# Delta-rule attention: key squares summed by ScalarE in PSUM, keys turned in the slot of their convolution

**Profile.** How to read it: one execution, slowest core, us unless ns; L and a number is a source line. 1 busy time by engine, 2 the same in 40 slices (tenths; PEclk the granted TensorE clock), 3 DMA queues, 4 the chain that set the end, 5 groups by cost and what they waited for, 6 DMA issues and landing times. The chain is left out here.

```text
span 3079.0 us, 51602 instructions
## 1 busy us (share of the span) xinstructions
PE 2656.9 (86%) x18582; PEld 1854.0 (60%) x18590; DVE 1964.5 (64%) x3979; ACT 1364.2 (44%) x2571; POOL 1518.4 (49%) x3383
## 2 busy tenths in 40 slices
PE   5677856369999999999999999999999999997597
PEld 2444344247767677676777777777676777676242
DVE  5355454256777777777777777777777777763413
ACT  5233132235545555555455555554555555443111
POOL 0111022065666666656666666666666656663000
PEclk9678978579999999999999999999999999999799
DMA  1011000111111111111111111111112111110000
GB/s 50 24 36 36 0 29 13 38 35 49 46 39 45 39 51 58 59 46 39 46 39 49 52 53 59 39 46 39 49 35 68 49 51 46 39 46 8 28 0 28
DMA packets 113748, 123.03 MB, mean 40 GB/s; under 512 B 75744, under 2 KB 93024, under 8 KB 104800
## 3 DMA queue, kind: packets, MB, share of 16 engines
q1 hardware_dynamic: 113504, 119.83, 12.5%
HBM read 101.20 MB, written 2.88 MB: 34 GB/s over the span
## 5 line engine op out<-in xcount | busy, mean ns | idle before, releaser
L1131 PE MATMUL psum<-x,d_w 128*128 128x512 f32 x1024 | 501.4, 614 | 52.6 <-DVE d_cv L1539 24.9
L1084 POOL TENSOR_TENSOR d_inv<-d_inv,d_prod 128x126 f32<-128x126 f32 (+22 forms) x992 | 364.4, 367 | 77.7
L1080 POOL TENSOR_TENSOR d_prod<-d_inv,d_blk 128x126 f32<-128x126 f32 (+22 forms) x992 | 349.4, 352 | 77.5 <-DVE d_blk L1637 2.3
L1396 ACT ACTIVATE d_Und<-psum,d_sc 128x128 f32<-128x128 f32 x448 | 139.8, 364 | 478.4 <-PE psum L1181 478.4
L1131 PEld LDWEIGHTS psum<-x,d_w 128*128 128x128 f32 x1024 | 187.5, 196 | 208.9 <-issue 153.4
L1140 PE MATMUL psum<-d_wz,x 128*128 128x256 f32 x1024 | 271.2, 387 | 3.7 <-DVE d_V L1568 0.2
L1539 DVE SCALAR_TENSOR_TENSOR d_cv<-psum,d_taps,d_cv 128x1023 f32<-128x1023 f32 (+2 forms) x192 | 243.5, 1268 | 20.3 <-ACT d_cv L1410 19.0
L1583 DVE SCALAR_TENSOR_TENSOR d_rest<-psum,d_mine,d_V 128x128 f32<-128x128 f32 x448 | 135.8, 345 | 174.6 <-PE psum L1240 174.4
L1171 PE MATMUL psum<-d_yq,d_wo 128*128 128x512 f32 x520 | 244.4, 603 | 0.8 <-ACT d_yq L1382 0.8
L1595 DVE SCALAR_TENSOR_TENSOR d_S<-d_S,d_mine,psum 128x128 f32<-128x128 f32 x384 | 115.4, 342 | 177.3 <-PE psum L1195 177.3
L1388 ACT ACTIVATE d_z<-psum 128x256 f32<-128x256 f32 x256 | 98.2, 383 | 267.9 <-PE psum L1140 267.9
(11 more groups left out here) (299 smaller groups left out, 5986.5 us busy)
## 6 DMA issues: line engine op xcount, KB each, us to landing
d_G<-rows SPq DMA_DIRECT2D x32, 1024.0 KB, 5.4
d_qe<-rows SPq DMA_DIRECT2D x32, 1024.0 KB, 4.7
d_w<-in_w_heads SPq DMA_DIRECT2D x17, 512.0 KB, 3.3
d_inv<-seed SPq DMA_DIRECT2D x32, 256.0 KB, 2.6
d_TT<-d_TTc SPq DMA_DIRECT2D x128, 64.0 KB, 2.3
m_bx<-m_xbc SPq DMA_DIRECT2D x16, 256.0 KB, 2.7
d_wz<-in_w_gates SPq DMA_DIRECT2D x16, 256.0 KB, 3.0
d_wo<-in_w_out SPq DMA_DIRECT2D x16, 256.0 KB, 2.6
```

The lines of the kernel that those rows point to most:

```text
L1080: pool.tensor_tensor(prod, T[:, 0:m, j:j + 1].to_broadcast([P, m, w]), mid(A[:, j, j + 1:], m), ALU.mult).then_inc(solve_step, 1)
L1084: pool.tensor_tensor(T[:, 0:m, j + 1:], T[:, 0:m, j + 1:], prod, ALU.add).then_inc(solve_step, 1)
L1131: mm = pe.matmul(wide[:, j * W:(j + 1) * W], t.w[:, kt, w * P:(w + 1) * P], x[:, kt, b * L + j * W:b * L + (j + 1) * W], start=kt == 0, st ...
L1396: ins = act.activation(t.Und[:, c % 2, r * P:(r + 1) * P], banks[3][:, r * P:(r + 1) * P], ACT.Copy, scale=sc(b)[:, 2, c, r:r + 1])
```

**Starting point.**

| | before |
|---|---|
| time, median of 3 (lowest, highest) | 3081.18 us (3080.58, 3081.77) |
| profiled execution: time, span | 3080.78 us, 3079.0 us |
| mean granted TensorE clock | 0.941 |
| PE busy | 2656.9 us (86%) |
| DVE busy | 1964.5 us (64%) |
| ACT busy | 1364.2 us (44%) |
| POOL busy | 1518.4 us (49%) |

**Computes.**

```python
# 2 batch rows of 1024 tokens, 16 key heads, 32 value heads, 128 wide
mixed = jax.nn.silu(conv).transpose(0, 2, 1)        # conv of 4 taps over time
q, k, v = jnp.split(mixed, [KEY_DIM, 2 * KEY_DIM], axis=-1)
q = q * lax.rsqrt((q * q).sum(-1, keepdims=True) + 1e-6)
k = k * lax.rsqrt((k * k).sum(-1, keepdims=True) + 1e-6)
...
def chunk_step(st, j):
    v_new = vc - jnp.einsum('BHLA,BHAU->BHLU', kcd, st)
    inter = jnp.exp(gc)[..., None] * jnp.einsum('BHLA,BHAU->BHLU', qc, st)
    out_c = inter + jnp.einsum('BHLM,BHMU->BHLU', intra, v_new)
    k_dec = kc * jnp.exp(gc[:, :, -1:] - gc)[..., None]
    st = st * jnp.exp(gc[:, :, -1])[..., None, None] + jnp.einsum('BHMA,BHMU->BHAU', k_dec, v_new)
    return (st, out_c)
```

**Patch.** Keys are turned one step earlier, straight from `ck` in the step that convolves them, and `K` holds three heads in turn. After each of the two copies out of PSUM, ScalarE squares the four turned 128x128 blocks in place in PSUM, each with a sum along its row (`accum_out`) into `kss`. The 128x1024 square of `ck`, the products that summed it and their PSUM use `nk` are gone. VectorE waits for the second set instead of `nk`. The constants stage loses constants that nothing reads.

```diff
-                 + only(scan, "z5") + only(follow, "kt0") + only(conv, "nk") + only(follow, "kt1") + only(scan, "z6")
+                 + only(scan, "z5") + only(conv, "kt0", "kt1") + only(scan, "z6")
...
 TensorE
-                    pe.matmul(pair(banks[2]), K(b)[:, c, :], t.Und[:, c % 2, :], start=True, stop=True).then_inc(state_add, 1)
+                    pe.matmul(pair(banks[2]), t.K[:, (it.n + 1) % 3, c, :], t.Und[:, c % 2, :], start=True, stop=True).then_inc(state_add, 1)
...
-                    if conv and c == 5:
-                        out = take("nk")
-                        pe.wait_ge(key_squared, z["key_squared"] + 1)
-                        norm(out, t.yq[:, :]).then_inc(spare_ready, 1)
...
-                    if follow and c == 5:
-                        turn("kt1", [cut(key(o), 4 + j) for j in range(4)])
+                    if conv and c == 5:
+                        turn("kt1", [cut(t.ck, 4 + j) for j in range(4)])
...
-                    if follow and c == 4:
-                        turn("kt0", [cut(key(o), j) for j in range(4)])
+                    if conv and c == 4:
+                        pe.wait_ge(key_done, z["key_done"] + 1)
+                        turn("kt0", [cut(t.ck, j) for j in range(4)])
...
 ScalarE
                 def move_k(i):
                     act.wait_ge(spare_ready, at[f"kt{i}"] + 1)
-                    act.activation(K(o)[:, 4 * i:4 * i + 4, :].rearrange("p c a -> p (c a)"), spare(f"kt{i}")[:, :],
-                                   ACT.Copy).then_inc(given(f"kt{i}"), 1)
+                    act.activation(t.K[:, it.n % 3, 4 * i:4 * i + 4, :].rearrange("p c a -> p (c a)"), spare(f"kt{i}")[:, :],
+                                   ACT.Copy).then_inc(key_turned, 1)
+                    act.wait_ge(key_turned, z["key_turned"] + i + 1)
+                    for j in range(4):
+                        m = cut(spare(f"kt{i}"), j)
+                        ins = act.activation(m, m, ACT.Square, accum_out=t.kss[:, 4 * i + j:4 * i + j + 1])
+                    ins.then_inc(given(f"kt{i}"), 1)
...
                     if conv and c == 4:
-                        if past:
-                            act.wait_ge(spare_ready, at["po1"] + 1)
-                        if follow:
-                            act.wait_ge(spare_ready, at["nq"] + 1)
-                        act.wait_ge(key_done, z["key_done"] + 1)
-                        act.activation(t.yq[:, :], t.ck[:, :], ACT.Square).then_inc(key_squared, 1)
                         begin(2)
...
-                    if follow and c == 5:
+                    if conv and c == 5:
                         move_k(1)
...
-                    if follow and c == 4:
+                    if conv and c == 4:
                         move_k(0)
...
 VectorE
                     if conv and c == 5:
-                        dve.wait_ge(spare_ready, at["nk"] + 1)
-                        dve.tensor_scalar(t.sums[:, 8:16], spare("nk")[:, 0:NC], 1e-6, None, ALU.add).then_inc(given("nk"), 1)
-                        moved(dve, "nk")
+                        moved(dve, "kt1")
+                        dve.tensor_scalar(t.sums[:, 8:16], t.kss[:, :], 1e-6, None, ALU.add).then_inc(key_summed, 1)
+                        dve.wait_ge(key_summed, z["key_summed"] + 1)
                         dve.reciprocal(t.ik[:, :], t.sums[:, 8:16]).then_inc(ik_ready, 1)
...
-        t.key, t.K = sb("key", [P, B, L]), sb("K", [P, B, NC, P])
+        t.key, t.K = sb("key", [P, B, L]), sb("K", [P, 3, NC, P])
+        t.kss = sb("kss", [P, NC])
```

More of the change, by code:

```diff
@@ L78, in last, with constants @@
     return ap.unsqueeze(2).to_broadcast([p, w, n])
-def constants(nc, k, banks):
-    with stage(nc, "zeroed", "selected", "blocks_drawn", "below_ready", "below_copied") as (
-            block, zeroed, selected, blocks_drawn, below_ready, below_copied):
+def constants(nc, k):
+    with stage(nc, "zeroed") as (block, zeroed):
         @block.gpsimd
@@ L87, in _ @@
             pool.memset(k.identb[:, :], 0.0)
+            pool.memset(k.far[:, :], 0.0)
             pool.memset(k.ones[:, :], 1.0)
@@ L91, in _ @@
             pool.memset(k.after[:, :], 1.0)
[L92 to L96, removed]
+            pool.memset(k.eps5[:, :], 1e-5).then_inc(zeroed, 1)
             pool.wait_ge(zeroed, 1)
@@ L101, in _ @@
                     pattern=[[-1, P]], channel_multiplier=1)
+            sel(out=k.far[:, :], in_=k.far[:, :], compare_op=ALU.is_ge, fill=FAR, base=0,
+                pattern=[[0, 4], [1, P]], channel_multiplier=-1)
             sel(out=k.upto[:, :], in_=k.upto[:, :], compare_op=ALU.is_ge, fill=0.0, base=0,
@@ L107, in _ @@
                 pattern=[[-1, P]], channel_multiplier=1)
[L109 to L130, removed]
 def layernorm(nc, k, banks, r, x, part):
@@ L884 @@
     "keys_seen", "rest_ready", "news", "decayed", "news_moved", "state_add", "state_ready", "outs", "gated",
-    "key_done", "key_copied", "key_squared", "ik_ready", "silu_done", "q_squared", "scales", "grams", "PT_ready",
+    "key_done", "key_copied", "key_turned", "key_summed", "ik_ready", "silu_done", "q_squared", "scales", "grams", "PT_ready",
     "mine_ready", "taps_ready", "ngc_ready", "rows_in", "decay_in", "qe_ready", "masked", "G_ready",
@@ L900, in __init__ @@
     def __init__(self, before, b, h, scan=False, follow=False, conv=False, past=False, load_wo=False, load_w=False):
+        self.n = before.n + 1 if before else 0
         self.before, self.b, self.h, self.o = before, b, h, 1 - b
@@ L925, in __init__ @@
         if conv:
-            here.update(key_done=1, key_squared=1, ik_ready=1, roots=1, taps_ready=1, ngc_ready=1, rows_in=16, masked=2, G_ready=2, product=4, started=4,
+            here.update(key_done=1, key_turned=2, key_summed=1, ik_ready=1, roots=1, taps_ready=1, ngc_ready=1, rows_in=16, masked=2, G_ready=2, product=4, started=4,
                         chained=8, tapped=4)
@@ L943, in steps @@
     wide = k.psum[:, 0:2, :].rearrange("p j l -> p (j l)")
-    key, qe, V, K, PT, TT, mine, sc = ((lambda m: (lambda p: m[:, p]))(m) for m in (
-        t.key, t.qe, t.V, t.K, t.PT, t.TT, t.mine, t.sc))
+    key, qe, V, PT, TT, mine, sc = ((lambda m: (lambda p: m[:, p]))(m) for m in (
+        t.key, t.qe, t.V, t.PT, t.TT, t.mine, t.sc))
     col = lambda m, p, f, c, r: m[:, p, f, c, r:r + 1]
@@ L957, in steps @@
             keys_seen, rest_ready, news, decayed, news_moved, state_add, state_ready, outs, gated,
-            key_done, key_copied, key_squared, ik_ready, silu_done, q_squared, scales, grams, PT_ready,
+            key_done, key_copied, key_turned, key_summed, ik_ready, silu_done, q_squared, scales, grams, PT_ready,
             mine_ready, taps_ready, ngc_ready, rows_in, decay_in, qe_ready, masked, G_ready,
@@ L1470, in _ @@
                             act.wait_ge(spare_ready, at["po1"] + 1)
-                        if conv:
-                            act.wait_ge(spare_ready, at["nk"] + 1)
+                        if follow:
+                            act.wait_ge(spare_ready, at["nq"] + 1)
                         square_y(first, 0)
@@ L1819, in program @@
         sb = lambda n, s, dt=F32: ctx.enter_context(nc.sbuf_tensor(n, s, dt))
[L1820 to L1825, removed]
+        k.ident, k.ones, k.mean_of = sb("ident", [P, P]), sb("ones", [P, P]), sb("mean_of", [P, P])
+        k.upto, k.after, k.eps5 = sb("upto", [P, P]), sb("after", [P, P]), sb("eps5", [P, 1])
+        k.identb, k.far = sb("identb", [P, P], BF16), sb("far", [P, 4 * P], BF16)
         x = sb("x", [P, KT, N])
@@ L1829, in program @@
         pairs = [k.psum[:, 2 * i:2 * i + 2, :].rearrange("p j l -> p (j l)") for i in range(4)]
-        constants(nc, k, banks)
+        constants(nc, k)
         with stage(nc, "loaded") as (block, loaded):
```

**Forecast.** The prediction took TensorE in lockstep with VectorE and ScalarE as the bound, the last to arrive deciding. A 3.6 us delay in 30 steps gives 108 us: 3081 + 108 - 2 = 3187 us, range 3155 to 3215 us; slower 0.93.

**Outcome.** Run time went up by 6.7%.

| | before | after |
|---|---|---|
| time, median (lowest, highest) | 3080.32 us (3078.24, 3081.77) | 3285.22 us (3283.73, 3293.52) |
| profiled execution: span | 3079.0 us | 3283.7 us |
| mean granted TensorE clock | 0.941 | 0.899 |
| PE busy | 2656.9 us | 2741.9 us |
| DVE busy | 1964.5 us | 1974.1 us |

The medians are of six runs each. The changed kernel is slower by 204.9 us; the ratio is 1.067, with a 95% interval of 1.0656 to 1.0684. The 29 steps between the first of VectorE's held rows and its last are longer by 6.8 us in the mean (74.88 less 68.06 us, from the reciprocal of one step to that of the next), which is 198 us of it; the rest lies at the two ends of the attention. TensorE does 506 instructions fewer and is busy 85 us longer: its products run slower.

What follows compares the result with a forecast made beforehand.

Steps and rivals of the forecast that it cites:

- The delay of about 3.6 us: VectorE's sum row, behind the second squares, moves from 1557.66 to near 1561.3; transposes and taps follow without idle time until TensorE's projection.
- I see nothing later: Rest of the step: nothing takes up the 3.6 us, since root refinement and gates also start from VectorE's later rows.
- Four squares and their reads: ScalarE after each key copy: four 128x128 squares, each with an accumulator read, estimated at 1.7 to 2.0 us.
- Two key copies with their squares: ScalarE: each copy with its squares about 2.4 us; the first ends near 1557.95, the second near 1561.3.
- TensorE's head start of 0.8 us: Without the key sums, TensorE's next product could start some 0.8 us earlier; ScalarE's first squares were to take that gain.
- the scaling of the news: ScalarE's scaling of the chunk's new values, at 1558.21 before, was to come only 0.2 us earlier.
- The removed products: TensorE's 16 products summing key squares, 1.84 us per step; only part returns, as the next product needs VectorE's rest vector.
- The sum row: VectorE's row behind the second squares: start moves from 1557.66 to near 1561.3; no longer duration was forecast.
- The smaller constants stage: Constants stage, outside the 30 steps: saves 1 to 3 us, entered as 2 us.

**Why the prediction had the direction right and the size wrong.**

The prediction was 3187 us, 3155 to 3215 us, and slower. The kernel before took 3080.3 us and the changed one 3285.2 us: slower, but by 205 us and not by 106. It missed the clock: VectorE, held 2.94 us longer in every step, accounts for some 88 us, and TensorE's clock, at its lower level behind the gap that this opens, for most of the rest, some 117 us.

- **The main cause.** In slot 5 VectorE, which works in order, waits for the second set of squares ahead of the transposes that TensorE needs. With that wait and the two small rows behind it moved after the last tap, and ScalarE's and TensorE's instructions unchanged, the clock was 1.00 through the step and the kernel took 3037.6 us: the whole slowdown went, and the time fell 43 us below the kernel before.
- **"The delay of about 3.6 us passes whole to TensorE and to the rest of the step."** It did, and at full clock a step is 2.94 us longer, 71.0 against 68.06 us, or about 88 us in 30 steps. The step of the prediction that failed is what follows, "I see nothing later": each step was priced at the delay alone, and the work behind it at the durations it had at full clock, without asking what the gap does to the clock. TensorE stands still for 2.6 us with two short gaps after it, and then its granted clock is 0.50 for some 10 us in place of 1.00. That is 4.1 us more a step (75.1 less 71.0), and some 117 of the 205 us over the run, where a few early steps lost less. With three unread products in the gap and VectorE held just as long, the kernel took 3187.5 us: 98 us came back from the clock alone, and twelve steps that still lost 1.6 us each account for about 20 us more. That this lies beside the predicted 3187 us is partly chance, since the prediction had put the hold 0.7 us a step too high, which these twelve steps happen to make up for.
- **Four squares and their reads were put at 1.7 to 2.0 us.** They took 1.22 us, since a read overlaps its square: 0.28 us for a pair. The durations of single rows were added where they overlap. Two key copies with their squares stand ahead of VectorE's wait, each put at 2.4 us and each about 1.85 us long, so VectorE was to wait 3.6 us longer for ScalarE and waited 2.55 us longer (idle 3.62 against 1.07 us).
- **ScalarE was to take TensorE's head start of 0.8 us.** It didn't: the first set of squares ended at 1559.19 us, and the scaling of the news, which waits for TensorE's product, began at 1559.25 us, 0.76 us sooner after `d_rest` than before. The removed products did fill a wait of TensorE, as said, so that only part of their 1.84 us could come back. The second key copy and its squares stand behind the news, so by these rows, and by no run, the hold of 2.94 us would have been some 0.8 us longer without the head start. With the wait moved, a step was 1.28 us shorter than before; the head start and the 0.42 us for which the value projection no longer waits make up most of it.
- **The sum row was left at its old 0.17 us.** It now reads SBUF instead of PSUM and took 0.56 us, ending at 1562.57 us as GpSimd's products ended at 1562.55. Without the squares it took 1.81 us, ended at the same point, and the time stayed at 3285.0 us; with a reduce in its place as well it took 0.16 us, while GpSimd was still multiplying, and the time was 3146.2 us. The Trainium skill states the mechanism in "SBUF — State Buffer", section "Who interferes with whom": VectorE shares a pair of SBUF ports with GpSimd, a `tensor_scalar` may take that pair and then waits until GpSimd's instruction is over, and a `tensor_reduce` on trn2 never does. The rows above agree, 1.81 and 0.56 us against 0.16 us.
- **The smaller constants stage** was put at 1 to 3 us, from no row. The first projection of the Mamba block starts at 22.4 us instead of 25.1 us, so this held.

**What to carry to other kernels.**

When a wait moves to a later event, look at what stands behind it on that engine's list: a result not needed in this step can be taken up after the instructions on which others wait. If the delay opens a gap in TensorE's work, price the work behind the gap at the lower clock as well, since that may cost more than the gap. And when an engine waits for two things at once, taking one away shows nothing; compare the end times of the row and of the other engines before a suspect is acquitted.

**What the runs showed of the hardware that was not expected.**

- Behind one gap of 2.6 us in a step of 75 us, with two of about 0.5 us after it, the granted clock was halved for some 10 us, in nearly every step; with the first gap filled by products, it stayed at 1.00 in most steps.
- The loss comes in levels and isn't proportional to the gap. Three kernels whose VectorE was held 2.94, 2.96 and 2.55 us longer than before (the changed one, the one without squares, the one with the reduce) had steps of 75.1, 75.1 and mostly 75.0 us; the last had also steps of 72.0 us. With the hold down to about 1.3 us there were steps of 69.35 us at full clock and of 71 us at 0.98, side by side. In the steps of 72.0 and of 71 us the clock stood at 0.50 for only some 3 us (a mean of 0.60 and 0.55 in two stretches of 2 us in the one, of 0.55 and 0.59 in the other). What decides between them from step to step was not tested.
- A `tensor_scalar` of eight columns from SBUF to SBUF took 0.17 us with GpSimd idle, and up to 1.87 us when it had to wait for the end of GpSimd's product. The reciprocal of eight columns took 0.20 us while GpSimd worked on the same kind of product (at 1557.86 us in the kernel before).
- ScalarE's accumulator read adds almost nothing to a chain of short squares: a square and its read come every 0.28 us, each row alone being 0.26 and 0.19 us.
